# Projections of an attention and channel-mix block in two 64-row tiles, one slot apart

## The diff under test

Each projection slot except the transposes is computed as two halves of 64 input rows: `begun` runs the lower 64 rows of both chunks, `finished` the upper 64. A block interleaves the lower half of one slot with the upper half of the slot begun before it; the two write different banks. Steps 5 and 7 hold a lone half each. The order of slots becomes v, kf, r, xT, wv, op, q, k (before, q stood ahead of op), and the tables of the other engines, two waits of the copies out of xT and the order of some transfers move with it. The ScalarE copy that made the high part of x is a work item of its own (`hi_x`), read from SBUF.

```diff
     PE_WORK = {
-        0: [("v", 0, 1)],
-        2: [("v", 1, 1)],
-        4: [("kf", 0, 1)],
-        5: [("kf", 1, 1)],
-        7: [("r", 0, 1)],
-        8: [("xT", 0, 2), ("xT", 1, 2)],
...
-        13: [("q", 0, 2)],
-        14: [("q", 1, 2)],
-        15: [("op", 0, -1)],
-        17: [("op", 1, -1)],
-        18: [("k", 0, 2)],
-        19: [("k", 1, 2)],
+        0: [(("v", 0, 1), ("k", 1, 1))],
+        2: [(("v", 1, 1), ("v", 0, 1))],
+        3: [(("kf", 0, 1), ("v", 1, 1))],
+        4: [(("kf", 1, 1), ("kf", 0, 1))],
+        5: [(None, ("kf", 1, 1))],
+        7: [(("r", 0, 1), None)],
+        8: [(("xT", 0, 2), ("xT", 0, 2)), (("xT", 1, 2), ("xT", 1, 2))],
+        9: [(("r", 1, 1), ("r", 0, 1))],
+        10: [(("wv", 0, 1), ("r", 1, 1))],
+        12: [(("wv", 1, 1), ("wv", 0, 1))],
+        13: [(("op", 0, -1), ("wv", 1, 1))],
+        14: [(("op", 1, -1), ("op", 0, -1))],
+        15: [(("q", 0, 2), ("op", 1, -1))],
+        17: [(("q", 1, 2), ("q", 0, 2))],
+        18: [(("k", 0, 2), ("q", 1, 2))],
+        19: [(("k", 1, 2), ("k", 0, 2))],
     }
...
     bank_of = {
-        ("v", 0): 0, ("v", 1): 2, ("kf", 0): 0, ("kf", 1): 1, ("r", 0): 0, ("xT", 0): 1, ("xT", 1): 2, ("r", 1): 0,
-        ("wv", 0): 0, ("wv", 1): 2, ("q", 0): 0, ("q", 1): 1, ("op", 0): 2, ("op", 1): 1, ("k", 0): 2, ("k", 1): 1,
+        ("v", 0): 1, ("v", 1): 2, ("kf", 0): 0, ("kf", 1): 1, ("r", 0): 0, ("xT", 0): 1, ("xT", 1): 2, ("r", 1): 1, ("wv", 0): 2, ("wv", 1): 0,
+        ("op", 0): 1, ("op", 1): 2, ("q", 0): 0, ("q", 1): 1, ("k", 0): 2, ("k", 1): 0,
     }
...
                 if kind == "xT":
+                    wait(act, x_split, CH * p)
+                    wait(act, mix_summed, MIXES * p)
+                    nc.scalar.copy(x_cols[:, m, 2:SEQ + 2], src[:, :]).then_inc(drained[kind, m], 1)
+                if kind == "hi_x":
                     if has(p - 1):
                         act.wait_ge(filled["r", 1], p)
-                    nc.scalar.copy(x_cols[:, m, 2:SEQ + 2], src[:, :])
-                    nc.scalar.copy(xs[:, 0, m, :], src[:, :]).then_inc(drained[kind, m], 1)
+                    act.wait_ge(drained["xT", m], p + 1)
+                    nc.scalar.copy(xs[:, 0, m, :], x_cols[:, m, 2:SEQ + 2]).then_inc(x_hi, 1)
...
+            def columns(dst, m, a, w, rows_of):
+                return [(dst[:, :], w[rows_of, pw, c, m * P:(m + 1) * P], a[rows_of, pa, c, :]) for pa, pw in SPLIT for c in range(CH)]
+
+            def tokens(dst, m, a, w, rows_of):
+                return [(dst[:, i * D:(i + 1) * D], a[rows_of, pa, c, (2 * m + i) * P:(2 * m + i + 1) * P], w[rows_of, pw, c, :])
+                        for i in range(2) for pa, pw in SPLIT for c in range(CH)]
...
+            def halves(begun, finished, b):
+                lower, upper = half(begun, b, 0), half(finished, b, 1)
+                if upper:
+                    pe.wait_ge(halved[finished[0], finished[1]], b + finished[2] + 1)
+                for at, u, n in sorted([(n / len(lower), 0, n) for n in range(len(lower))] +
+                                       [(n / len(upper), 1, n) for n in range(len(upper))]):
+                    dst, lhs, rhs = (lower, upper)[u][n]
+                    ins = nc.tensor.matmul(dst, lhs, rhs, start=(u == 0 and n == 0), stop=(u == 1 and n == len(upper) - 1),
+                                           skip_group_check=True)
+                    if u == 0 and n == len(lower) - 1:
+                        ins.then_inc(halved[begun[0], begun[1]], 1)
+                    if u == 1 and n == len(upper) - 1:
+                        ins.then_inc(filled[finished[0], finished[1]], 1)
```

More of the change, by code:

```diff
@@ L73, in attention_and_channel_mix @@
     PE_WORK = {
-        0: [("v", 0, 1)],
-        2: [("v", 1, 1)],
-        4: [("kf", 0, 1)],
-        5: [("kf", 1, 1)],
-        7: [("r", 0, 1)],
-        8: [("xT", 0, 2), ("xT", 1, 2)],
-        9: [("r", 1, 1)],
-        10: [("wv", 0, 1)],
-        12: [("wv", 1, 1)],
-        13: [("q", 0, 2)],
-        14: [("q", 1, 2)],
-        15: [("op", 0, -1)],
-        17: [("op", 1, -1)],
-        18: [("k", 0, 2)],
-        19: [("k", 1, 2)],
+        0: [(("v", 0, 1), ("k", 1, 1))],
+        2: [(("v", 1, 1), ("v", 0, 1))],
@@ L89, in attention_and_channel_mix @@
+        17: [(("q", 1, 2), ("q", 0, 2))],
+        18: [(("k", 0, 2), ("q", 1, 2))],
+        19: [(("k", 1, 2), ("k", 0, 2))],
     }
     ACT_WORK = {
[L91 to L104, removed]
+        0: [("k", 0, 1)],
+        1: [("k", 1, 1)],
+        2: [("copy", 3, -1)],
+        3: [("v", 0, 1)],
+        4: [("v", 1, 1), ("hi_r", 0, 1)],
+        5: [("kf", 0, 1), ("hi_r", 1, 1)],
+        6: [("kf", 1, 1)],
+        7: [("copy", 0, 0), ("square", 0, 1)],
+        8: [("square", 1, 1)],
+        9: [("xT", 0, 2), ("xT", 1, 2)],
+        10: [("r", 0, 1)],
@@ L105, in attention_and_channel_mix @@
+        11: [("r", 1, 1), ("hi_o", 0, -1)],
+        12: [("copy", 1, 0), ("hi_o", 1, -1)],
+        13: [("hi_x", 0, 2), ("hi_x", 1, 2)],
+        16: [("hi_k", 0, 2)],
         17: [("copy", 2, 0)],
-        18: [("hi_k", 0, 2)],
-        19: [("k", 0, 2), ("hi_k", 1, 2)],
+        18: [("q", 0, 2), ("hi_k", 1, 2)],
+        19: [("q", 1, 2)],
     }
     DVE_WORK = {
-        0: [("k", 1, 1), ("mix_r", 0, 1)],
-        1: [("mix_r", 1, 1), ("stats", 0, 2)],
-        2: [("stats", 1, 2), ("stats", 2, 2)],
@@ L113, in attention_and_channel_mix @@
[L113 to L116, removed]
-        10: [("mult", 0, -1)],
[L118 to L123, removed]
+        0: [("k", 0, 1), ("stats", 0, 2)],
@@ new lines, in attention_and_channel_mix @@
+        1: [("k", 1, 1), ("stats", 1, 2)],
+        2: [("stats", 2, 2), ("stats", 3, 2), ("moments", 0, 2), ("moments", 1, 2), ("moments", 2, 2), ("moments", 3, 2), ("ln", 0, 2)],
+        3: [("mix_r", 0, 1)],
+        4: [("turned", 2, 0), ("mix_r", 1, 1)],
+        5: [("recip", 0, -1)],
+        8: [("spread", 0, -1)],
+        9: [("turned", 3, 0)],
+        10: [("mult", 0, -1)],
+        11: [("mult", 1, -1)],
+        12: [("lo_o", 0, -1), ("lo_o", 1, -1)],
+        13: [("wv", 0, 1), ("mix_k", 0, 2)],
@@ L124, in attention_and_channel_mix @@
+        14: [("turned", 0, 1), ("wv", 1, 1)],
+        15: [("op", 0, -1)],
+        16: [("op", 1, -1)],
         17: [("mix_k", 1, 2)],
-        18: [("op", 1, -1)],
-        19: [("turned", 1, 1), ("k", 0, 2)],
+        18: [("q", 0, 2)],
+        19: [("turned", 1, 1), ("q", 1, 2)],
     }
     POOL_WORK = {
[L129 to L133, removed]
+        3: [("rstd", 0, 2)],
@@ L134, in attention_and_channel_mix @@
+        4: [("rows", 0, 2), ("rows", 1, 2)],
+        5: [("lo_r", 0, 1), ("rows", 2, 2)],
+        6: [("lo_r", 1, 1), ("rows", 3, 2)],
+        7: [("square", 0, 1)],
         8: [("square", 1, 1), ("lo_square", 0, 1)],
         9: [("lo_square", 1, 1)],
[L136 to L140, removed]
+        10: [("d", 0, 2)],
+        11: [("d", 1, 2)],
+        13: [("x", 0, 2)],
+        14: [("x", 1, 2)],
@@ L141, in attention_and_channel_mix @@
+        16: [("res", 0, 1), ("res", 1, 1)],
+        17: [("res", 2, 1), ("res", 3, 1)],
         18: [("lo_k", 0, 2)],
-        19: [("res", 2, 1), ("res", 3, 1)],
+        19: [("lo_k", 1, 2)],
     }
     NR = 3
-    SLOTS = [slot for j in range(NS) for slot in PE_WORK.get(j, [])]
+    SLOTS = [begun for j in range(NS) for begun, _ in PE_WORK.get(j, []) if begun]
     bank_of = {
-        ("v", 0): 0, ("v", 1): 2, ("kf", 0): 0, ("kf", 1): 1, ("r", 0): 0, ("xT", 0): 1, ("xT", 1): 2, ("r", 1): 0,
-        ("wv", 0): 0, ("wv", 1): 2, ("q", 0): 0, ("q", 1): 1, ("op", 0): 2, ("op", 1): 1, ("k", 0): 2, ("k", 1): 1,
+        ("v", 0): 1, ("v", 1): 2, ("kf", 0): 0, ("kf", 1): 1, ("r", 0): 0, ("xT", 0): 1, ("xT", 1): 2, ("r", 1): 1, ("wv", 0): 2, ("wv", 1): 0,
+        ("op", 0): 1, ("op", 1): 2, ("q", 0): 0, ("q", 1): 1, ("k", 0): 2, ("k", 1): 0,
@@ L227, in attention_and_channel_mix @@
         drained = {(kind, m): sem(f"drained_{kind}{m}") for kind, m, _ in SLOTS}
-        x_split, apart_ready, mix_summed, mix_hi, mix_split = (
-            sem("x_split"), sem("apart_ready"), sem("mix_summed"), sem("mix_hi"), sem("mix_split"))
+        halved = {(kind, m): sem(f"halved_{kind}{m}") for kind, m, _ in SLOTS if kind != "xT"}
+        x_hi, x_split, apart_ready, mix_summed, mix_hi, mix_split = (
+            sem("x_hi"), sem("x_split"), sem("apart_ready"), sem("mix_summed"), sem("mix_hi"), sem("mix_split"))
         qk_hi, act_hi, squared, act_split = sem("qk_hi"), sem("act_hi"), sem("squared"), sem("act_split")
@@ L327, in turn @@
                     move_dens(b - 1, 3)
-                    move_heads(b - 1, 1)
                 if has(b + 1):
@@ L334, in turn @@
                     move_inverses(b - 1)
+                    move_heads(b - 1, 1)
                 if has(b):
@@ L341, in turn @@
                     move_shifts(b + 1, 0, 1 - parity)
-                if has(b):
```

(57 more changed lines are left out.)

## The program it belongs to

```python
xn = _layernorm(x)
x = x + attn(xn) + ffn(xn)

# attn                                   # ffn
q, k, v = projections of xn              x_prev = xn shifted by one token
scores = q k^T / sqrt(16), causal        r = sigmoid((mu_r*xn + (1-mu_r)*x_prev) W_r^T)
attn = softmax(scores)                   k = (mu_k*xn + (1-mu_k)*x_prev) W_k^T
return (attn v) o_proj                   return r * (relu(k)**2 W_v^T)
```

## Baseline

| | before |
|---|---|
| median of 3 runs | 1658.68 us (1658.15 to 1659.18) |
| profiled execution, its own time | 1655.52 us |
| span in the profile | 1653.6 us |
| granted TensorE clock, mean | 0.986 |
| PE busy | 1588.0 us (96%), 12672 matmuls |
| PEld busy (weight loads) | 1053.3 us (64%), 12672 loads |
| DVE busy | 1422.2 us (86%) |
| ACT busy | 1102.6 us (67%) |
| POOL busy | 1095.9 us (66%) |
| PE idle before slots, for DVE (mix_k) | 16.9 us |
| PE idle before maxima, for DVE (maxes) | 12.9 us |

### Profiler output for the unedited kernel

The page is one execution under the profiler, slowest core; times in us unless marked ns, Lnnn a source line. Parts: engine busy times, 40 slices in busy tenths (PEclk is TensorE's granted clock), DMA queues, the critical chain, the costliest instruction groups (busy, mean ns, idle before and its releaser), DMA issues. The chain is left out here.

```text
span 1653.6 us, 38154 instructions
## 1 busy us (share of the span) xinstructions
PE 1588.0 (96%) x12672; PEld 1053.3 (64%) x12672; DVE 1422.2 (86%) x5170; ACT 1102.6 (67%) x1480; POOL 1095.9 (66%) x1577
## 2 busy tenths in 40 slices
PE   4899999999999999999999999999999999999985
PEld 4566666666666666666666666666666666666643
DVE  6888888898888898888898888899888889888872
ACT  3466776666777666677676677666677666677643
POOL 6467676667776767767766767666767666777531
PEclk9899999999999999999999999999999999999987
DMA  5323344432344433344442344443334443234411
GB/s 147 81 67 80 96 112 118 117 79 74 92 111 118 118 90 76 79 114 115 118 100 77 80 105 112 118 112 78 79 93 112 118 118 79 77 90 111 105 28 40
DMA packets 92675, 158.53 MB, mean 96 GB/s; under 512 B 30016, under 2 KB 62912, under 8 KB 92480
## 3 DMA queue, kind: packets, MB, share of 16 engines
q1 hardware_dynamic: 92480, 156.10, 38.4%
HBM read 18.61 MB, written 16.78 MB: 21 GB/s over the span
## 5 line engine op out<-in xcount | busy, mean ns | idle before, releaser
L606 DVE CUSTOM_DVE_ANT_0 top<-top,causal 128x512 f32<-128x512 f32 (+3 forms) x2048 | 950.7, 522 | 175.2 <-PE top L688 171.7
L508 ACT ACTIVATE probs<-score 128x1024 f32<-128x1024 f32 x640 | 657.1, 1027 | 223.1 <-PE score L705 199.6
L414 POOL TENSOR_SCALAR_AFFINE_SELECT probs<-probs 128x256 f32<-128x256 f32 (+1 forms) x896 | 453.4, 520 | 493.6 <-ACT probs L508 486.9
L688 PE MATMUL top<-k_stack,q_stack 63*128 63x512 f32 (+3 forms) x2048 | 390.0, 376 | 16.8 <-DVE maxes L606 12.9
L688 PEld LDWEIGHTS top<-k_stack,q_stack 63*128 63x128 f32 x2048 | 203.8, 185 | 239.9 <-issue 116.2
L728 PE MATMUL attn<-probs,v_ones 128*17 128x512 f32 (+3 forms) x4096 | 330.0, 440 | 0.9 <-POOL probs L414 0.9
L705 PE MATMUL score<-q_stack,k_stack 64*128 64x512 f32 (+3 forms) x2048 | 313.7, 323 | 5.4 <-ACT probs L508 5.4
L606 DVE DVE_READ_ACCUMULATOR2_ANT maxes<- 128x1 f32 x2048 | 293.0, 143 | 0.0
L705 PEld LDWEIGHTS score<-q_stack,k_stack 64*128 64x128 f32 x2048 | 203.3, 187 | 14.5 <-ACT probs L508 6.0
L728 PEld LDWEIGHTS attn<-probs,v_ones 128*17 128x17 f32 x4096 | 92.9, 97 | 91.4 <-issue 55.0
L656 PE MATMUL bank<-w_o,mix_k 128*128 128x256 f32 x768 | 109.1, 293 | 16.9 <-DVE mix_k L565 16.9
(11 more groups left out here) (76 smaller groups left out, 1924.4 us busy)
## 6 DMA issues: line engine op xcount, KB each, us to landing
q_stack<-split_a SPq DMA_DIRECT2D x192, 256.0 KB, 4.4
k_stack<-split_b SPq DMA_DIRECT2D x192, 256.0 KB, 4.9
x_in<-x SPq DMA_DIRECT2D x32, 512.0 KB, 3.9
o_c<-o_cols SPq DMA_DIRECT2D x256, 64.0 KB, 2.8
out<-total SPq DMA_DIRECT2D x32, 512.0 KB, 3.0
q_stack<-shifts SPq DMA_DIRECT2D x512, 2.0 KB
dens<-o_cols SPq DMA_DIRECT2D x128, 8.0 KB
o_inv<-dens SPq DMA_DIRECT2D x64, 16.0 KB
```

The costliest lines, as they stand in the source:

```text
L414: ins = nc.gpsimd.affine_select(out=view, in_=view, compare_op=ALU.is_ge, fill=0.0, base=0, pattern=[[0, view.shape[1]], [1, P]], channel_ ...
L508: nc.scalar.activation(probs[:, (NS * b + j) % NPB, :, :], score[:, :, :], ACT.Exp).then_inc(exp_done, 1)
L606: ins = nc.vector.tensor_tensor_reduce(out=part, in0=part, in1=causal[:, SEQ - keys:SEQ], scale=1.0, scalar=LOWEST, op0=ALU.add, op1=ALU.m ...
L688: ins = nc.tensor.matmul(top[u][:, at:at + keys], qs[rows_of, at_pair, tile * P:(tile + 1) * P], ks[rows_of, at_pair, 0:keys], start=True, ...
```

## Measured

Run time went up by 11.9%.

The changed kernel takes 1857.85 us (median of 4, 1849.81 to 1861.21) against 1658.41 us: ratio 1.1195, 95% interval 1.1159 to 1.1231. It is 12% slower; the forecast was 4% faster. The profiled execution took 1858.05 us, its span is 1856.3 us. From the first to the last exponential of scores 1750.5 us pass, for 1565.8 us before, so 185 of the 203 us are lost in the batches, which now take 54.3 to 57.0 us for 49.2 us; 13 us are lost ahead of the first one and 5 us behind the last.

The account below looks back on a forecast made before the run. TensorE, busy 96% of the span, was taken as the bound. Fifteen blocks of 1.30 us for fourteen of 1.60 save 93 us; VectorE takes a third, leaving about 60: likeliest 1598 us, between 1530 and 1690.

Parts of the forecast that it names:

- the sum: Whole run: 15 x 1.30 us against 14 x 1.60 saves 2.9 us a batch, 93 us; about 60 us after VectorE.
- The blocks: TensorE's projections, maxima and scores: 64-row tiles everywhere remove borders, saving 0.20 us at the slot, 0.10 us behind it.
- The feared rival: TensorE blocks: half pairs take 0.13 us, not 0.116; block about 1.65 us, time near 1735 us; slower in all 0.26.
- VectorE's share: VectorE, busy 9.91 of 10 us in the k and v stretch, takes back a third of the 93 us.
- the 60 us forecast: Whole run: about 60 us saved, what remains of 93 us after VectorE takes a third.

## Review

### Why the prediction was wrong

**The main cause** is not the 64-row tiling but an order of transfers that came with it. The change issues the move of the second half of the heads behind that of the inverses instead of ahead of the k stack. ScalarE's next copy of `attn` may not overwrite its buffer until the move has landed, so it waits 4.7 us in every batch; the exponentials behind it are late, TensorE idles 3.9 us in one batch looked at and then works about 5.6 us at 1.2 GHz. With that order alone put back, the changed kernel took 1685 us in place of 1858; the old kernel with that order alone took 1876 us (one run) in place of 1659.

**The step that failed** is the sum: it added up what TensorE gains at the borders of its blocks, 93 us, left VectorE a third of it, and took the order of the transfers for free, although the change names it among what moves. The trace before had the price: in one batch the inverses were issued at 822.01 us and the copy that needs the heads moved had started at 819.66, so a move behind the inverses had to hold that copy up by the issue of both (1.33 and about 2.5 us) and a landing. In the old kernel with that order the copy waited 6.0 us a batch.

**The clock** was not in the forecast at all. With 16 filler matmuls in TensorE's idle time the mean granted clock went from 0.917 to 0.967 and the time from 1858 to 1809.5 us (one run), so about 48 us of the loss, net of what the filler itself delays, are TensorE at 1.2 GHz around the stall; the transfer wait itself stayed. The other 124 of the 172 us that the order cost are near the 115.5 us that TensorE stood still in these waits. The Trainium skill (TensorE: Matmul & The Clock Gate, HAM oscillation — how this bites in real kernels) tells of a matmul kernel whose waits for DMA drop the clock to half each time; the trace agrees, with 0.52 and 0.50 of full clock granted in the 4 us in which one such wait ended, though here TensorE waited for ScalarE, and ScalarE for the DMA.

**The blocks: mechanism right, size nearly.** The forecast was 0.30 us less per round of block, maxima and scores. Measured: 1.98 us for 2.26. The Trainium skill (TensorEngine Tiling (Array Packing), Key Properties) says that a change of tiling mode drains TensorE; the trace agrees in so far as a block among 64-row maxima and scores lasts 1.39 us for 1.60, load and drain not parted. Not all work is on 64 rows, as the forecast had it: the products of probabilities and values still use 128, and a block behind them lasts 1.51 us. The feared rival, 0.13 us for a pair of halves of 256 columns, did not come: within a block such pairs start 0.116 us apart (806.11 to 807.27 for ten), and the block of 1.39 us holds six pairs of 512 columns. So the kernel is slower, but not by the way that the forecast had for it.

**VectorE's share: right engine, wrong form.** I gave it a third of the gain, spread over the batch, as it was busy for 9.91 of 10 us; those ten, 790 to 800, lie ahead of most of the k and v slots, and in the next ten it was 8.74. With the transfers in order VectorE took all of the gain: the batch took 48.5 to 50.9 us against 49.2. The place was one work item, the mix of k in step 13, where it ran beside a GpSimd subtraction and took 1.71 us; TensorE then waited for maxima, and in some batches fell to half clock. With the mix moved two steps later as well, the time was 1637 us, 1.2% faster than before, and the same kernel with whole 128-row slots 1668 us. So in the schedule that lets it through the tiling is worth 31 us, half of the 60 us forecast; against the old kernel, with its own schedule, it is 22 us. In the new tables whole slots wait 32.8 us for maxima in a step where only halves have work, so part of the 31 us may belong to the tables. Where the rest of the 60 us went, no run shows.

**Fill and drain** were left out: the first exponential starts at 77.8 us for 65.1 us, and the end follows the last exponential by 28.0 us for 22.7. This stays in all kernels with halves (77.0 and 27.6 us in the fastest one); whole slots with the new tables have 72.1 and 23.8 us, so the halves make part of it, 4.9 and 3.8 us.

What no run parted is which of the other table moves costs what; whole slots with both repairs are 0.7% slower than the old kernel.

### What to carry to other kernels

Read every line that a diff moves, above all in the queue that issues transfers in order: for each, find what waits for it, and compare in the trace before the time of its new neighbour with the time its reader runs. Where a kernel's small matmuls use row tiles, putting the large ones on the same tiles can save a drain at each border, but price the new schedule's waits first. A gain in the engine that bounds a kernel shows only if the next engine has no dense spot: repair the spot, then measure.

### What the runs showed of the hardware

- A VectorE operation of two SBUF tensors (`mixed`, 128 x 512) took 0.74 us alone and 1.71 us when a GpSimd subtraction of 1.28 us had begun 0.13 us ahead of it. The Trainium skill (SBUF — State Buffer, SBUF: two separate sides) says that VectorE with two SBUF inputs and a GpSimd operation that reads SBUF share a port pair, which the first holds for its whole instruction; the trace agrees, since the mix ends at 809.21, 0.56 us after the subtraction.
- A pair of 64-row halves with a load each kept the cadence of one 128-row matmul with one load, 0.116 us for 256 columns (ten pairs from 806.11 to 807.27 us), though it is twice the instructions.
- Short gaps can halve the clock too: 0.58, 0.27 and 0.16 us of idle time in three neighbouring microseconds preceded a fall to 0.50, while waits of 0.62 and 0.27 us close together in another batch did not.
